# Layer 0's swept recurrence: 384 columns in place of 512 in the streaming matmul of each round

**Profiler page.** The page is one execution under the profiler, slowest core; times in us unless marked ns, Lnnn a source line. Parts: engine busy times, 40 slices in busy tenths (PEclk is TensorE's granted clock), DMA queues, the critical chain, the costliest instruction groups (busy, mean ns, idle before and its releaser), DMA issues. The chain is left out here.

```text
span 988.6 us, 15415 instructions
## 1 busy us (share of the span) xinstructions
PE 905.6 (92%) x6234; PEld 517.4 (52%) x6234; DVE 417.7 (42%) x715; ACT 446.4 (45%) x1491; POOL 230.8 (23%) x140
## 2 busy tenths in 40 slices
PE   7848888888989988899999999999999999999986
PEld 4416667667764444344444444445555544554543
DVE  4599999999966654600000000002005400302653
ACT  4667777777635443233333333333333333334542
POOL 3209999899820000110000000000000000000410
PEclk9968999999999997999999999999999999999887
DMA  3020000000000000200000000000000000000000
GB/s 80 15 51 1 1 1 2 1 1 1 1 1 6 2 24 11 80 1 1 1 1 1 1 1 2 1 1 1 1 1 1 1 1 1 1 1 2 1 24 11
DMA packets 10320, 8.30 MB, mean 8 GB/s; under 512 B 7346, under 2 KB 8610, under 8 KB 10152
## 3 DMA queue, kind: packets, MB, share of 16 engines
q1 hardware_dynamic: 10248, 7.31, 3.0%
HBM read 5.47 MB, written 0.26 MB: 6 GB/s over the span
## 5 line engine op out<-in xcount | busy, mean ns | idle before, releaser
L895 PE MATMUL L2p_z<-stream 128*128 128x512 bf16 x943 | 366.8, 390 | 0.0
L937 ACT ACTIVATE L2yx<-L2p_z 32x2 f32<-32x2 f32 x1024 | 165.3, 161 | 323.0 <-PE L2p_z L914 323.0
L914 PEld LDWEIGHTS L2p_z<-L2yx,L2v 64*32 64x32 f32 x2048 | 137.6, 104 | 224.7 <-ACT L2yx L937 218.5
L914 PE MATMUL L2p_z<-L2yx,L2v 64*32 64x2 f32 x2048 | 225.5, 178 | 1.0 <-PEq L811 0.9
L776 POOL TENSOR_TENSOR hc<-hs,cb 128x1024 f32<-128x1024 f32 x64 | 149.7, 2360 | 11.6 <-DVE hs L723 11.5
L562 PEld LDWEIGHTS p_y<-ident,hc 128*128 128x128 f32 x1024 | 125.1, 193 | 10.3 <-POOL hc L776 1.1
L1602 DVE COPY xn<-L2yx 32x512 f32<-32x512 f32 (+1 forms) x2 | 0.8, 384 | 302.7 <-ACT L2yx L937 302.7
L562 PE MATMUL p_y<-ident,hc 128*128 128x128 f32 x1024 | 125.7, 277 | 0.0
L1602 POOL COPY xn<-L2yx 32x128 f32<-32x128 f32 x1 | 0.3, 284 | 484.0 <-SPq L1945 484.0
L723 DVE TENSOR_TENSOR_SCAN hs<-d_a,p_bb 128x1024 f32<-128x1024 f32 x48 | 109.8, 2287 | 6.6 <-ACT d_a L659 0.5
L895 PEld LDWEIGHTS L2p_z<-stream 128*128 128x128 bf16 x943 | 90.1, 96 | 15.1
(11 more groups left out here) (513 smaller groups left out, 883.0 us busy)
## 6 DMA issues: line engine op xcount, KB each, us to landing
y_l<-in_pick SPq DMA_DIRECT2D x1, 768.0 KB
b_parts<-part SPq DMA_DIRECT2D x6, 128.0 KB, 2.3
c_parts<-part SPq DMA_DIRECT2D x6, 128.0 KB, 2.3
pos<-in_pos SPq DMA_DIRECT2D x1, 512.0 KB, 3.6
ao<-in_at_o SPq DMA_DIRECT2D x1, 512.0 KB, 4.1
L1w<-in_L_w SPq DMA_DIRECT2D x1, 297.0 KB
L3w<-in_L_w SPq DMA_DIRECT2D x1, 297.0 KB
x_tok<-in_x SPq DMA_DIRECT2D x2, 128.0 KB, 3.0
```

The costliest lines, as they stand in the source:

```text
L895: pe.matmul(p_z[:, 1, 0:each], stream[:, 0:128], stream[:, 0:each], start=True, stop=True)
L914: pe.matmul(p_step[:, t % 2], v[:, 0:C], yx[:, NB * t:NB * (t + 1)], start=True, stop=True).then_inc(s("preact"), 1)
L937: act.activation(yx[0:C, NB * (t + 1):NB * (t + 2)], p_step[:, t % 2], ACT.Sigmoid).then_inc(s("state"), 1)
```

**Starting point.**

| What | Value |
|---|---|
| median of 3 executions | 990.17 us (988.23 to 991.03) |
| profiled execution, its own time | 990.42 us |
| its span | 988.6 us |
| mean granted clock of TensorE | 0.962 |
| L1011 (the sweep's sigmoids), first to last start | 308.8 to 340.1 us |
| L1011, count and median of one | 96, 210 ns |
| VectorE's wait ahead of L1033 for the sweep's last sigmoid | 2.5 us |
| VectorE's wait ahead of L1131 for `pe_gram` | 2.3 us |

**Reference program.**

```python
wx = batchnorm(x @ W.T) * gamma + beta        # all tokens at once
h = 0
for t in range(1024):                         # two batches side by side
    h = sigmoid(V @ h + wx[t])                # 32 channels
    out[t] = h
```

**Change tried.** The one streaming matmul of rounds 1 to 47 takes the first 384 columns of `stream` and `p_fill` in place of all 512. The four of round 0, the three behind the last round and the two behind the comparison keep 512.

```diff
@@ -953,6 +953,7 @@
                     p_fill = ps(tag + "p_fill", [128, BANK], stack=s2)
+                    BESIDE = 384
                     SEG = 16
@@ -986,7 +987,10 @@
                                     pe.matmul(p_z[0:C, f, 0:NB * n], v[:, 0:C], by_batch[:, cols], start=True, stop=True).then_inc(s("preact"), 1)
-                                keep_streaming(pe, p_fill[:], 4 if i == 0 else 1)
+                                if i == 0:
+                                    keep_streaming(pe, p_fill[:], 4)
+                                else:
+                                    pe.matmul(p_fill[:, 0:BESIDE], stream[:, 0:128], stream[:, 0:BESIDE], start=True, stop=True)
                             keep_streaming(pe, p_fill[:], 3)
```

**Forecast.** The streaming matmul was taken to bound each round of layer 0's sweep by 0.05 us; 47 x 0.05 = 2.35 us off 990.17 us gives 987.8 us, 8 times in 10 between 985.6 and 990.3 us.

**Effect.** About level: a run takes 0.16% less time than it did.

| What | 512 columns (before) | 384 columns (after) |
|---|---|---|
| median, 20 executions each | 989.60 us | 988.25 us |
| lowest to highest | 988.23 to 996.02 us | 986.13 to 989.04 us |
| ratio, 95% interval | | 0.9984 (0.9976 to 0.9992) |
| span of the profiled execution | 988.6 us | 987.2 us |
| first to last sigmoid of the sweep | 308.8 to 340.1 us | 309.5 to 338.6 us |

The ratio is a gain of 1.6 us, between 0.8 and 2.4 us; the medians alone differ by 1.35 us. In another comparison the changed kernel stood at 988.41 us against 989.22 us, ratio 0.9985 (0.9965 to 1.0004). Over the four sets of executions behind this document 11 of 79 executions of the kernel before took 994 us or more, and none of 32 of the changed kernel; no trace of such an execution was kept.

The account below looks back on a forecast made before the run.

Parts of the forecast that it names:

- What bounds a round: Layer 0's sweep: the streaming matmul, not the sigmoid, frees TensorE last, by 0.05 us in each round.
- The size: Layer 0's sweep: the period falls from 0.65 to about 0.60 us; 47 x 0.05 = 2.35 us gained.
- VectorE would not take it back: In the sweep VectorE has slack: it waited 2.5 us for the sweep's end and 2.3 us for the matmul inside.
- What follows moves up with the sweep's end: Behind the sweep: what follows starts at its end and should move up with it, keeping the 2.35 us.
- The clock as the way to a slower time: Sweep or 380 to 390 us: 8 more microseconds at half speed cost some 4 us, near 992 us; held unlikely.

Follow-up runs that it names:

- eight traces: Three traces with 512 columns, five with 384, some delayed 1.2 to 4.4 us by more streaming matmuls behind the sweep's last round; ratios to before 0.9984 to 1.0033.
- the second pair: Both kernels run and traced once more with unchanged code: 384 columns 988.41 us against 989.22 us; 512 columns 989.11 us, one execution.

**Why the prediction was right.**

The prediction was 987.8 us, a gain of 2.35 us or 0.24%, too small to pass 0.3%. Measured were 988.25 us and a gain of 1.6 us (0.8 to 2.4). The main cause of the gain is that the 47 shortened streaming matmuls set TensorE free 0.05 us sooner in each round, which took the sweep from 31.3 to 29.1 us. That the time came within 0.45 us is in part luck: the prediction started from 990.17 us, the median of three executions, where 20 gave 989.60 us, and this made up for more than half of what the gain was put too high by.

- **What bounds a round.** The prediction said that the streaming matmul, not the sigmoid, frees TensorE last, by 0.05 us a round, though the profile put the wait down to ScalarE. That was right, and it is shown from both sides. With 384 columns the sweep took 29.1 us in place of 31.3. With 768 columns it took 36.1 us, and the next weight load came 0.11 us later after the sigmoid's start, as 256 columns at 0.217 us for 512 make it (0.107 us). With 256 columns, or none, a round at the upper clock still took 0.60 us, against 0.61 us with 384. So 512 columns lie on the path by 0.05 us and 384 end just as the chain of matmul (0.33 us) and sigmoid (0.27 us) releases TensorE.
- **The size.** 47 rounds at 0.05 us were put at 2.35 us. The sweep gave 2.2 us in both traces of the changed kernel against both of the one before, 0.047 us a round.
- **VectorE would not take it back.** Its waits shrank from 2.5 and 2.3 us to 1.6 and 1.3 us and stayed above zero.
- **What follows moves up with the sweep's end.** This step is the weak one. In the first pair of traces the stage between the sweep and layer 2 took 82.3 us in place of 80.6, and the part behind layer 2 took 78.2 in place of 79.7. Moving that stage alone by 1.2 to 4.4 us, with more streaming matmuls between the sweep and it, changed the kernel's time by about as much (512 columns and 2.3 us of delay: 2.7 us slower, 0.7 to 4.7), so it does pass shifts on. But it passes them on with a spread: over eight traces it took 80.1 to 82.6 us, with 17 to 27 us at the lower clock in it. The sweep's 2.2 us lie inside the interval of the measured gain, 0.8 to 2.4 us; whether the stage takes some of it back (over the eight traces it was 0.8 us longer on average with 384 columns, the two groups overlapping) stays open.
- **The clock as the way to a slower time.** The prediction named it, first for the sweep and then for the stretch behind 380 us. In the sweep it held at 1.00 with 384 columns. It was nearer than thought: with 256 columns it fell about 4 us into the sweep, the sweep took 40.4 us and the kernel 1002.3 us. The prediction's reason for holding this unlikely, that TensorE stays nearly gapless, was no safeguard: by its records TensorE was busy for 3.82 of the 4.00 us ahead of that fall. Behind the sweep the prediction priced 8 more microseconds at the lower clock at 4 us. The first pair of traces had 10 more of them and a stage 1.7 us longer, the second pair 7 more and a stage 2.5 us longer, both less than half a microsecond for each; but over all eight traces the two do not go closely together (24 us with 82.6 and with 80.8 us), so no price is shown. A stage in which TensorE is busy for only part of the time (7.64 of the 10 us from 390 us on in the kernel before) would lose less than TensorE does, which was not tried.

The Trainium skill bears on two of these. "TensorE: Matmul & The Clock Gate", section "Back-to-back issue gap", has the isolated gap between matmuls at the upper clock as N / 2.4 + 2.5 ns, which is 216 ns for 512 columns; the trace agrees, with 217 ns between streaming matmuls in a row. The 131 ns that the same section has for a sustained stream of pairs of weight load and matmul do not fit these. The same page, section "Step-by-step: what each phase is for", says that TensorE may load the next weights while a matmul still runs, when the row groups don't conflict or the load goes to the background weight buffer. Between streaming matmuls the trace agrees: with 768 columns the second one's load began 0.02 us after the first one's record. For the f32 load that waits for the sigmoid no such overlap is seen: with 768 columns the sigmoid began 0.43 us ahead of the load, where 0.27 us is enough. The load began 0.07 us ahead of the end of the streaming matmul's record with 768, 512 and 384 columns alike, and 0.02 us ahead with 256. That the load stays behind the columns is what put 512 columns on the path.

**What to carry to other kernels.**

When an engine's filler work ends at almost the moment that a wait is released, the profile names the wait and hides the filler. Look for a round without the filler, or with less of it, and compare the distance from the producer's start to the consumer's start: here 0.27 against 0.32 us. Filler can be worth trimming down to that distance, but each step has to be measured, with the granted clock beside it: a quarter less was worth 2.2 us in this sweep, and with half less the clock fell and the kernel took 14 us more.

**What the runs showed of the hardware that was not expected.**

- Beside eight f32 passes of up to 64 columns in a round of 0.6 us, the granted clock stayed at 1.00 over the whole sweep of 29 us with 384 streamed columns a round. With 256, and with none, it fell to 0.50 about 4 us into the sweep.
- Once it had fallen, more streaming was worse: a round took 0.89 us with 256 columns (1.2 GHz) and 0.72 us with none, and the kernel with 256 took 1002.3 us and the one with none 994.9 us. In both the clock was still low at the sweep's end, and the stage behind it took 4 us more than before.
- The time at the lower clock behind the sweep differs between executions of the same kernel: 27 and 24 us in two traces of 384 columns. The stage's length differs by up to 2.5 us over eight traces, as much as the whole effect of this change.
- The column of the granted clock can read 1.00 where TensorE is slow: at the start of the execution traced with 768 columns four f32 matmuls took 3.78 us in place of 1.95, and the sweep began 5.7 us late, while the column read 1.00 in both traces.
